# The first quad's halves split and transposed one by one, the near bias loaded by quads, and the first batch's v copied by ScalarE, in a kernel of one attention layer with a mixture of experts

## The diff under test

Four things are altered, all of them around round -1 and the start of round 0.

- On DVE, the making of the shift columns moves from ahead of round -1's chain of sums to behind the first half's `qk_n`, and each half of quad 0 is split right behind its own `qk_n`, not both behind the second.
- On SP, the near bias is loaded in 4 groups of 8 DMAs, one group for each quad, each with its own semaphore. The first half of quad 0 is transposed between groups 1 and 2, the second half between groups 2 and 3; the store of the pad rows comes behind group 3. `near` waits for its quad's group.
- On PE, block 0 waits for the first half's transposes alone (`stacked_first`), and block 4 for those of the second.
- The copies of v for quads 0 to 2 of batch 0 go from GpSimd to ACT; quad 3's stays on GpSimd. The scaling of `w_1` on GpSimd moves from between rounds -1 and 0 to behind quad 3's copy, in block 7 of round 0's list.

```diff
+def stacked_by(g, batches):
+    return STACKED * batches - (STACKED // 2 if g == 0 else 0)
...
@@ SP
-                        src[...]).then_inc(stacked[g], 16)
+                        src[...]).then_inc(
+                            stacked_first if (bb, g, half) == (0, 0, 0) else stacked[g], 16)
...
-            for first in range(0, P, REPEATS):
-                skewed = bass.AP(bias_line.tensor, P - 1 - first, [[TOEP - 1, REPEATS], [REPEATS * TOEP, HEADS], [1, NEAR]])
-                sp.dma_start(bias_near[first:first + REPEATS], skewed).then_inc(bias_loaded, 16)
+            def load_bias(g):
+                for first in range(0, P, REPEATS):
+                    skewed = bass.AP(bias_line.tensor, GROUP * g * REPEATS * TOEP + P - 1 - first,
+                                     [[TOEP - 1, REPEATS], [REPEATS * TOEP, GROUP], [1, NEAR]])
+                    sp.dma_start(bias_near[first:first + REPEATS, GROUP * g:GROUP * (g + 1), :],
+                                 skewed).then_inc(bias_loaded[g], 16)
+            load_bias(0)
+            load_bias(1)
+            stack(0, 0, 0)
+            load_bias(2)
+            stack(0, 0, 1)
+            load_bias(3)
             sp.dma_start(rows[PAD_ROW0:ROWS, :], pad_rows[EXPERTS * SLOTS:, :]).then_inc(pads_stored, 16)
...
@@ PE, scores
                 if i == QUAD0[g] and h == 0:
-                    pe.wait_ge(stacked[g], STACKED * (b + 1))
+                    if not later(b) and i == 0:
+                        pe.wait_ge(stacked_first, STACKED // 2)
+                    else:
+                        pe.wait_ge(stacked[g], stacked_by(g, b + 1))
+                if not later(b) and i == min(m for m in range(NBLK) if BLOCKS[m][1]) and h == 0:
+                    pe.wait_ge(stacked[0], stacked_by(0, 1))
...
@@ ACT, a_stage
+                if name == "v" and not later(bb) and n < QUADS - 1:
+                    act.wait_ge(a_free, a_at(bb, "qkv", TILES - 1) + 1)
+                    first = 2 * PAIRS + 2 * n
+                    nc.scalar.copy(v_one[:, 2 * n:2 * n + 2, :, :, 0:HD].rearrange("p g t h d -> p g (t h) d"),
+                                   qkv[:, first:first + 2].rearrange("p g t (h d) -> p g (t h) d", d=HD)).then_inc(v_copied, 1)
...
@@ GpSimd
-                elif name == "v":
+                elif name == "v" and (later(bb) or n == QUADS - 1):
+                    if not later(bb):
+                        pool.wait_ge(v_copied, QUADS - 1)
...
                         if name == "carry_v" and b:
                             a_stage(v, "v", n)
+                            if not c:
+                                pool.wait_ge(later_loaded, LATER)
+                                nc.gpsimd.tensor_scalar(w_1[:], w_1[:], ln2[:, 0:1], None,
+                                                        ALU.mult).then_inc(weights_scaled, 1)
...
             round_(-1, True, False, False)
             pool.wait_ge(x_loaded, 16 * (BATCH - 1))
-            pool.wait_ge(later_loaded, LATER)
-            nc.gpsimd.tensor_scalar(w_1[:], w_1[:], ln2[:, 0:1], None, ALU.mult).then_inc(weights_scaled, 1)
...
@@ DVE; shift_columns() holds L1266 to L1276 unchanged, which go from where they stood
                         ALU.mult).then_inc(qk_n_ready, 1)
+                    if not later(bb) and n == 0:
+                        shift_columns()
+                    for step in () if later(bb) else range(SPLIT_STEPS):
+                        first_split(0, SPLIT_STEPS * n + step)
...
@@ DVE, near
+                if not later(b) and block == QUAD0[g] and heads[0] == 0:
+                    dve.wait_ge(bias_loaded[g], 16 * (P // REPEATS))
...
             round_(-1, True, False, False)
-            for step in range(QUAD_STEPS):
-                first_split(0, step)
-            dve.wait_ge(bias_loaded, 16 * (P // REPEATS))
             dve.wait_ge(later_loaded, LATER)
```

More of the change, by code:

```diff
@@ L370, in bass_postln_attention_moe @@
         line_stored = sem("line_stored")
-        bias_loaded = sem("bias_loaded")
+        bias_loaded = [sem(f"bias_loaded{g}") for g in range(QUADS)]
         shift_ready = sem("shift_ready")
@@ L390, in bass_postln_attention_moe @@
         stacked = [sem(f"stacked{g}") for g in range(QUADS)]
+        stacked_first = sem("stacked_first")
         v_copied = sem("v_copied")
@@ L490, in stack @@
                         dst[:, g, half].rearrange("p (n s) -> p n s", s=P),
-                        src[:, first:first + HALF * GROUP, :].rearrange("p n s -> p (n s)")).then_inc(stacked[g], 16)
+                        src[:, first:first + HALF * GROUP, :].rearrange("p n s -> p (n s)")).then_inc(
+                            stacked_first if (bb, g, half) == (0, 0, 0) else stacked[g], 16)
             for b in range(BATCH):
@@ L515, in _ @@
                     for half in range(2):
-                        stack(bb, g, half)
+                        if (bb, g) != (0, 0):
+                            stack(bb, g, half)
             for g in range(QUADS):
-                sp.wait_ge(stacked[g], STACKED * BATCH)
+                sp.wait_ge(stacked[g], stacked_by(g, BATCH))
             sp.wait_ge(near_added, NNEAR * BATCH)
@@ L1168, in split_step, with shift_columns @@
                                           words[:, 0, :, 0:1, :].to_broadcast([P, n_th, 2, HD // 2])).then_inc(done, 1)
+            def shift_columns():
+                dve.wait_ge(shift_ps, 3)
+                for half in range(2):
+                    n = HALF * HEADS
+                    set_up(nc.vector.tensor_copy(
+                        shift_q[:, n * half:n * (half + 1)].rearrange("p (g t h) -> p t g h", g=PAIRS, t=HALF),
+                        ps[:, 2, n * half:n * (half + 1)].rearrange("p (t g h) -> p t g h", g=PAIRS, t=HALF)))
+                for part in range(3):
+                    place = q_tok[:, :, SHIFT0 + part]
+                    set_up(nc.vector.tensor_copy(place, shift_q))
+                    if part < 2:
+                        set_up(nc.vector.tensor_tensor(shift_q, shift_q, place, ALU.subtract))
             def first_split(g, step):
@@ L1227, in a_stage @@
                         for g in range(QUADS):
-                            dve.wait_ge(stacked[g], STACKED * bb)
+                            dve.wait_ge(stacked[g], stacked_by(g, bb))
                     split_step(step, slice(HALF * HEADS * half, HALF * HEADS * (half + 1)), qk_n[:], qk_split)
@@ L1265, in _ @@
             nc.vector.tensor_copy(shift_b, ps[0:BUCKETS, 1, 0:HEADS]).then_inc(shift_ready, 1)
[L1266 to L1276, removed]
             def near(b, unit):
```

## What the kernel has to compute

```python
xn = _rms_norm(x, ln1_w)
q = (xn @ Wq).reshape(B, S, HEADS, HEAD_DIM)
k = (xn @ Wk).reshape(B, S, HEADS, HEAD_DIM)
v = (xn @ Wv).reshape(B, S, HEADS, HEAD_DIM)
q = _normalize_kq(q)
k = _normalize_kq(k)
bias = rel_bias[bucket]                      # bucket: by distance, 32 of them
attn = jnp.einsum('bqhd,bkhd->bhqk', q, k) + bias
attn = attn * scale[None, :, None, None]
attn = jnp.where(causal[None, None], attn, -1000000.0)
attn = jax.nn.softmax(attn, axis=-1)
y = jnp.einsum('bhqk,bkhd->bqhd', attn, v).reshape(B, S, E)
y = y @ Wo + x
z = _rms_norm(y, ln2_w)
z = jax.nn.relu(z @ W1) @ W2
```

## The kernel as it stood

| | us |
|---|---|
| median of 3 runs | 771.35 (771.3 to 775.82) |
| the profiled execution, its own time | 774.6 |
| its span in the profile | 772.8 |
| PE busy | 659.5 (85%) |
| DVE busy | 505.4 (65%) |
| ACT busy | 480.7 (62%) |
| GpSimd (POOL) busy | 272.5 (35%) |

### One profiled run, no edit

The page is one execution under the profiler, slowest core; times in us unless marked ns, Lnnn a source line. Parts: engine busy times, 40 slices in busy tenths (PEclk is TensorE's granted clock), DMA queues, the critical chain, the costliest instruction groups (busy, mean ns, idle before and its releaser), DMA issues.

```text
span 772.8 us, 13909 instructions
## 1 busy us (share of the span) xinstructions
PE 659.5 (85%) x4813; PEld 354.8 (46%) x4813; DVE 505.4 (65%) x1370; ACT 480.7 (62%) x1112; POOL 272.5 (35%) x228
## 2 busy tenths in 40 slices
PE   3528878889999999998999998989998999899960
PEld 1302212223332433342433343356665999898950
DVE  3858897666998856989856467613432566868653
ACT  2118677788776878777868878641432665475651
POOL 3400120103303175203173004461470455676752
PEclk9759899999998999999989999999999999999995
DMA  7854401380002570001670000250011223342513
GB/s 199 100 105 83 83 1 28 50 142 1 2 1 28 107 135 8 2 7 23 110 137 1 1 1 2 71 204 1 1 53 43 62 71 95 93 133 71 148 39 109
DMA packets 108739, 49.21 MB, mean 64 GB/s; under 512 B 74660, under 2 KB 103886, under 8 KB 108654
## 3 DMA queue, kind: packets, MB, share of 16 engines
q1 hardware_dynamic: 104066, 39.16, 25.2%
q0 software_dynamic: 4352, 8.99, 3.4%
q10 hardware_dynamic: 252, 0.19, 0.1%
HBM read 20.06 MB, written 12.53 MB: 42 GB/s over the span
## 4 chain that ended last, share of the span: by engine, by line
PE 50%; DVE 23%; ACT 14%; DMA 5%; issue 5%; SPq 2%; POOL 1%; DVEq 0%; ACTq 0%
ACT probs L905 12%; PE ps L637 11%; PE ps L825 6%; PE ps L833 5%; PE ps L620 5%; PE ps L760 4%; PE ps L753 4%; PE ps L669 3%; DVE ps L1287 3%; PE ps L708 3%; PE ps L702 2%; DVE ps L1292 2%; DMA picked<-kt_mem,qt_mem 2%; PE ps L649 2%; DVE mem L1155 1%
## 5 line engine op out<-in xcount | busy, mean ns | idle before, releaser
L905 ACT ACTIVATE probs<-ps 128x512 f32<-128x512 f32 (+2 forms) x640 | 309.1, 572 | 114.8 <-DVE ps L1287 67.7
L637 PE MATMUL ps<-probs,v_one 128*9 128x512 f32 (+3 forms) x1536 | 169.1, 514 | 19.7 <-ACT probs L905 16.1
L620 PE MATMUL ps<-qt_mem,kt_mem 64*128 64x512 bf16 (+3 forms) x768 | 128.2, 341 | 33.3 <-DMA qt_mem<-mem 22.6
L1287 DVE TENSOR_TENSOR ps<-ps,mem 128x240 f32<-128x240 f32 (+1 forms) x320 | 100.1, 381 | 24.3 <-PE ps L620 23.4
L1107 POOL DMA_INDIRECT picked<-kt_mem,qt_mem x72 | 81.7, 1135 | 76.2 <-DVE kt_mem L1537 71.0
L620 PEld LDWEIGHTS ps<-qt_mem,kt_mem 64*128 64x128 bf16 x768 | 33.0, 94 | 152.5 <-ACT probs L905 96.0
L1063 POOL DMA_INDIRECT rows<-stage,idx x64 | 61.8, 966 | 67.6 <-DVE idx L1403 49.3
L1292 DVE TENSOR_TENSOR ps<-ps,mem 128x256 f32<-128x256 f32 (+1 forms) x128 | 63.7, 543 | 33.3 <-PE ps L620 32.9
L637 PEld LDWEIGHTS ps<-probs,v_one 128*9 128x9 f32 x1536 | 23.7, 89 | 76.0 <-ACT probs L905 50.1
L1537 DVE TENSOR_SCALAR kt_mem<-ps,qt_mem 128x128 f32<-128x128 f32 x72 | 25.2, 350 | 46.2 <-PE ps L833 45.9
L939 ACT ACTIVATE mem<-ps,kt_mem 128x128 f32<-128x128 f32 x144 | 40.7, 374 | 17.2 <-PE ps L825 17.2
(11 more groups left out here) (211 smaller groups left out, 1069.9 us busy)
## 6 DMA issues: line engine op xcount, KB each, us to landing
qt_mem<-rows SPq DMA_DIRECT2D x72, 65.0 KB, 1.9
mem<-in_moe_w SPq DMA_DIRECT2D x2, 2048.0 KB, 13.1
xs<-in_x SPq DMA_DIRECT2D x4, 512.0 KB, 6.9
x_all<-picked SPq DMA_DIRECT2D x8, 256.0 KB, 3.1
out<-xs SPq DMA_DIRECT2D x8, 256.0 KB, 2.8
mem<-bias_line SPq DMA_DIRECT2D x8, 240.0 KB, 9.9
qkv<-picked SPq DMA_DIRECT2D x6, 256.0 KB, 3.4
picked<-kt_mem,qt_mem POOLq DMA_INDIRECT x72, 2.4
```

The lines of the kernel that those rows point to most:

```text
L620: nc.tensor.matmul(ps[:, BANK_SCORES + unit % SCORE_SLOTS, cols], k_t[part, g, j // CT, at_k:at_k + P], q_t[part, g, qc, at_q + lo:at_q + ...
L637: mm = nc.tensor.matmul(ps[32 * h:32 * h + HD + 1, BANK_O, lo:CHUNK], v_one[:, 2 * g + h // 2, j, h % 2, :], probs[:, unit % PROB_SLOTS, a ...
L905: nc.scalar.activation(probs[:, slot, cols], ps[:, bank, cols], ACT.Exp).then_inc(exp_done, 1)
L1287: nc.vector.tensor_tensor(bank, bank, bias_near[:, first, off:off + hi - lo], ALU.add).then_inc(near_added, 1)
```

## Measured

The edit saved 0.89% of the run time.

| | before | after |
|---|---|---|
| median, us (12 executions each) | 771.96 (770.27 to 775.82) | 766.04 (763.49 to 769.84) |
| span of the profiled execution, us | 772.8 | 764.5 |
| PE, DVE, ACT busy, us | 659.5, 505.4, 480.7 | 654.1, 504.8, 481.7 |
| GpSimd busy, us | 272.5 | 271.1 |
| mean granted clock | 0.935 | 0.949 |

The time is 0.9911 of that before, with a 95% interval of 0.9891 to 0.9931, which is about 6.9 us less; the medians themselves lie 5.9 us apart. DVE, ACT and GpSimd are busy for within 2 us as long as before, PE for 5.4 us less at a higher mean granted clock; what the change altered is when the work starts. These are the rows of the timeline of the changed kernel that answer to the earlier trace rows.

What follows compares the result with a forecast made beforehand. DVE's own list was taken to set block 0's start: its terms, added from the last projection at about 28.7 us, gave 47.7 us, 6.2 earlier, so 771.35 - 6.2 is about 765 us, range 761 to 769.5.

Steps and rivals of the forecast that it cites:

- a first bias addition 6.2 us earlier: Start of block 0: the first bias addition on DVE at 47.7 us instead of 53.9, kept by the rounds behind it.
- 1.9 us lost beside GpSimd's square: DVE, first qk_n behind the last projection: stretched by up to 1.9 us beside GpSimd's square; without this, nearer 763.3 us.
- 1.2 for the first normalisation: DVE, first half of quad 0: its qk_n, starting when the last projection is copied, takes 1.2 us.
- 2.8 for the shift columns: DVE, ahead of block 0: making the shift columns takes 2.8 us, as from 22.9 to 25.75 before.
- 2.3 for a split: DVE, ahead of block 0: splitting the first half of quad 0 takes 2.3 us.
- 8.5 for the second half's sum, roots and normalisation: DVE, second half of quad 0: 8.5 us from its sum to the end of its qk_n.
- 2.3 for its split: DVE, second half of quad 0: its split takes 2.3 us, the last term ahead of the first bias addition.
- The second half's transposes: SP, quad 0: issued at about 47.5 us, landing about 4.6 later at 52, ahead of block 4.
- The step that missed: DVE, round -1: the first half's sums and roots, no longer behind the shift columns, finish while the last projections are copied.
- the bias loads only as early enough: SP, near bias: that of quads 0 and 1 is issued from 25.5 us, early enough; no cost was counted.
- the copies of v only as idle work: ACT, batch 0: the copies of v lie in idle time; no cost or gain was counted.
- The strongest way to the other side: Round 0: quad 1's transposes held up and PE's clock lowered, giving 773 us; held unlikely, slower by over 1% 0.07.

## Afterwards

### Why the prediction was right

The prediction was 765 us, from a first bias addition 6.2 us earlier. The changed kernel took 766.04 us beside 771.96, 0.9911 of the kernel before (0.9891 to 0.9931, a gain of 5.3 to 8.4 us), and the first bias addition came 6.2 us earlier, counted from the copy of the last projection (6.7 us as the two traces stand, since the last projection itself was 0.46 us earlier in one of them).

**The main cause.** Block 0 needs only the first half of the sequence. Before, the whole first quad was split first, and then four transposing DMAs were issued one behind the other, while DVE idled for 6.0 us and no compute engine had work. Now the first half's transposes are issued 11 us before DVE is done with the second half, and block 0 waits for them alone. With every other part of the change left in and only that wait widened to both halves again, the kernel took 771.43 us, 0.9996 of the kernel before (0.9975 to 1.0018), and DVE idled 5.5 us again: the rest of the change is worth under 2 us as long as that wait stands. With this part alone, and nothing else of the change, the first bias addition came 19.1 us behind the last projection, beside 19.0 in the changed kernel and 25.3 before, and the kernel took 766.0 us beside 771.49 (0.9948, 0.9923 to 0.9974).

**The sum, term by term.** The prediction added up DVE's own list from the last projection on: 1.9 us lost beside GpSimd's square, 1.2 for the first normalisation, 2.8 for the shift columns, 2.3 for a split, 8.5 for the second half's sum, roots and normalisation, and 2.3 for its split; 19.0 in all. The changed kernel's trace has 2.95 us for the normalisation beside the square, against 1.23 for the undisturbed one (so 1.7 lost), 2.8, 2.2, 8.8 and 2.2, then 0.2 for a small operation on v's mean that the sum left out, and 19.04 in all. The single terms were off by up to 0.3 us either way; that the total came out to 0.04 is luck. The 1.9 was the length of a DVE operation beside the square in the kernel before (1.94 us, where it takes 0.29 alone); the loss that it shows is 1.65. The second half's transposes were expected in flight from 47.5 to 52 us and ahead of block 4; they were issued at 47.2 and 48.4 us and landed at most 3.4 us after their issue, ahead of block 4's scores at 54.3 us, which did not wait for them.

The loss beside the square shows in the rows: the square ran from 28.21 to 30.10 us, and the normalisation that began 0.02 us later took 2.95 us instead of 1.23 and ended 1.08 us behind the square. The Trainium skill, page "SBUF — State Buffer", section "Who interferes with whom", says that a DVE instruction with two SBUF inputs contends with a GpSimd instruction that reads SBUF, that the port pair which the two share is an exclusive lock, and that the order of issue decides which of them is blocked. The trace agrees: the normalisation, issued second, had nearly all of its 1.23 us behind the square.

**The step that missed.** The prediction let the sums and roots come out from behind the shift columns and counted this among what lets DVE start with the last projection. That step was not needed: the move was worth nothing that was measured. With the columns back in their old place and all else changed, the kernel took 766.12 us (0.9911, 0.9880 to 0.9941), beside 766.4 us for the changed kernel on the same chip, and the first bias addition came 18.4 us behind the last projection, not 19.0. DVE had 2.4 us of idle time ahead of the last projection in the changed kernel, which the columns would nearly fill. The square cost DVE about as much where it fell on the roots (1.87 us instead of 0.29) as on the normalisation, and the roots left behind the last projection took 2.2 us without that loss, less than the 2.8 us of the columns. That idle time was 0.8 us in a second trace of the changed kernel, and nothing in an execution whose projections were done at 25.8 us, so the move may be worth something in other executions; this stays open.

**What was waved through and had a small price.** The prediction took the bias loads only as early enough and the copies of v only as idle work. Loading the bias whole and ahead of the transposes held the issue of q's transpose for 7.45 us instead of 1.3, so that DVE waited 0.9 us for the first scores: by this trace, loading by quads is worth about 1.0 us in the changed kernel. The copies of v and the scaling of w_1, put back on GpSimd, made the same stretch 0.6 us longer, in the trace of a single execution. The three parts do not add up: with the columns in their old place, v on GpSimd and the bias whole all at once, the stretch was only 0.1 us longer than in the changed kernel. There the first scores, though q's transpose was held for 6.01 us, still came 1 us ahead of DVE.

**What kept the gain.** The strongest way to the other side was that the last bias group and the pad rows, now issued behind the second half's transposes, hold up quad 1's, or that a lower clock eats the gain. Neither happened: at the sum over batch 1's squares, some 16 us into the round, the changed kernel was 6.5 us ahead in one trace and 6.0 in another, about as much as at the first bias addition. The granted clock was 0.51 of full speed (the level of 1.2 GHz) before and 0.50 after from 34 to 51 us, where PE had little or nothing to do; from 51 to 60 us it was 0.60 before, and 1.00, the 2.4 GHz level, after. In these two traces the clock came up to the 2.4 GHz level at 58 and at 51 us, each time some us after PE's continuous work began (at 53.2 and 47.5 us). How soon it comes up differs between executions: in the second trace of the changed kernel it was at 54.5 us, and the mean from 51 to 60 us was 0.81.

**What stays open.** The kernel with the split by halves alone was measured at 0.9948 (0.9923 to 0.9974), a gain of 4.0 us (5.5 by the medians), though its trace has the first bias addition 6.1 us earlier. The kernel with the bias loaded whole, ahead of the transposes, measured beside it, gained 4.2 us (2.9 to 5.7) where its trace says 5.3. The changed kernel itself gained 6.9 and, on another occasion, 6.0 us (3.6 to 8.3). It was not timed beside the split alone, and the intervals overlap. The traces speak against further gains from its other parts: a round later, counted from the last projection, the split alone was at 140.8 us and the changed kernel at 141.9 and 142.1. But each of these is one execution, so whether the other parts carry up to 2 us was not settled.

### What to carry to other kernels

Where a chain of DMAs stands between the last preparation and the first use, ask what the first use truly needs, issue that part as soon as it exists, and give it a semaphore of its own; its flight cost nothing here, since the preparation of the rest took longer. Once the transfers are hidden, the gain is bounded by the preparing engine's own list, and that list, added up from the trace of before with the stretching by the engine beside it, gave the new start to within half a microsecond here. Keep large loads out from ahead of such transfers on the same queue, and try each further reordering by itself: the move of the shift columns brought nothing here, and made the stretch that it was to shorten 0.7 us longer in the traces.

### What the runs showed of the hardware

**A transposing DMA behind large loads was held at its issue.** With about 2.4 MB of bias and pad rows issued ahead, k's transpose was still issued in 1.38 us, but the issue of q's, right behind it, took 6.01 and 7.45 us, and 1.32 where only two groups of bias stood ahead; SP could issue nothing else meanwhile. The longest time from a transpose's issue to its landing was 8.9 and 10.4 us in these two kernels and 3.4 in the changed one. The Trainium skill, page "DMA: Bandwidth & Descriptors", section "Queues, rings and completion order", says that each DMA engine takes the descriptors of a ring in ring order; the late landing behind the loads agrees with that. SP itself was held at the issue as well, as its rows of 6.01 and 7.45 us show.

**Two executions of one kernel differ by more than a part of the change is worth, and the granted clock is one of the reasons.** The projections of round -1 were done at 25.8 us in one of the eight traced executions and at 28.0 to 29.0 in the seven others, though PE's instructions up to there are the same in all. The second half's eight projection matmuls in three of them, first where block 0 waits for both halves, then in the two traces of the changed kernel:

```profile
21.98 3.14 PE L693 MATMUL ps<-w_qkv,qk_n 128*128 128x384 f32 x8
```

```profile
22.22 5.29 PE L692 MATMUL ps<-w_qkv,qk_n 128*128 128x384 f32 x8
```

```profile
23.67 4.54 PE L692 MATMUL ps<-w_qkv,qk_n 128*128 128x384 f32 x8
```

From 15 to 28 us the granted clock was 1.00, 0.74 and 0.87 in these three. The clock does not explain all of it: the last of them had the higher clock of the two, but began these matmuls 1.5 us later and was done with them later. The first took 766.3 us as a whole, where the median of its kernel was 771.4. A part worth under 1 us is therefore read here from a stretch of the trace, counted from a point behind the projections, and not from the time of one execution.
